# The projection of the turned key-value block as three split passes instead of one full fp32 matmul

### What is the reference?

```
h = einsum('bhid,oi,od->bho', x, weighted_sum, weight)    # x 4 x 512 x 256 x 4
# attention on layernorm(h), 16 heads of 16 channels
q, k = phi(q), phi(k)                                     # phi(t) = exp(-0.5 t*t)
kv = einsum('bhnd,bhne->bhde', k, v)
z = 1.0 / (einsum('bhnd,bhd->bhn', q, k.sum(2)) + 1e-06)
out = einsum('bhnd,bhde,bhn->bhne', q, kv, z)
attn = einsum('bnc,oc->bno', out, proj_w) + proj_b
x = x + gamma * attn
# then an MLP with gelu on rmsnorm(x), and a spectral layer on layernorm(h)
```

### Which lines change?

`kv_proj` takes split operands and runs three passes for each half, all of 256 columns. ScalarE rounds the turned block out of PSUM (`kvt_split`), behind the third `v_copy` of the next batch, and for the last batch behind `xn2_split(0)`; VectorE writes the rest (`kvt_lo_split`) where it made the copy. The weights are split once, `proj_split` on ScalarE behind `c2_hi_split` and `proj_lo_split` on VectorE ahead of `c2_lo_split`. `warm`, `ws_sb` and `neg_b` are now parts of `xn` and `qk`.

```diff
         xn = sb("xn", [P, TT, C])
+        warm = xn[:, 0, 0:P]
...
-        ws_sb = sb("ws_sb", [P, T])
-        m_full = ws_sb[:].rearrange("p (m n) -> p m n", m=CH)
         qk = sb("qk", [P, TT, C])
+        ws_sb = qk[:, PAIR:TT, :].rearrange("p t n -> p (t n)")
+        m_full = ws_sb.rearrange("p (m n) -> p m n", m=CH)
...
+        proj_hi = sb("proj_hi", [P, CH, C], F32R)
+        proj_lo = sb("proj_lo", [P, CH, C], F32R)
...
-        kvt = sb("kvt", [P, CH, P])
-        neg_b = sb("neg_b", [P, T])
+        kvt_hi = sb("kvt_hi", [P, CH, P], F32R)
+        kvt_lo = sb("kvt_lo", [P, CH, P], F32R)
+        neg_b = qk[:, 0:PAIR, :].rearrange("p t n -> p (t n)")
...
             def kv_proj(b):
 
-                pe.wait_ge(kvt_ready, b + 1)
+                pe.wait_ge(kvtlo_ready, b + 1)
                 if b == 0:
-                    pe.wait_ge(proj_scaled, 1)
+                    pe.wait_ge(projlo_ready, 1)
                 for c in range(CH):
-                    mm = nc.tensor.matmul(ps[:, KV_BANK, c * C:(c + 1) * C], kvt[:, c, :], proj[:, c, :],
-                                          start=True, stop=True)
+                    mm = split_mm(ps[:, KV_BANK, c * C:(c + 1) * C], kvt_hi[:, c, :], kvt_lo[:, c, :],
+                                  proj_hi[:, c, :], proj_lo[:, c, :], True, True)
                 mm.then_inc(g_done, 1)
...
+            def kvt_split(b):
+                act.wait_ge(kvt_done, b + 1)
+                if b >= 1:
+                    act.wait_ge(g_done, b)
+                copy(kvt_hi[:].rearrange("p c n -> p (c n)"), ps[:, KV_BANK, 0:C], kvthi_ready)
+
+            def proj_split():
+                act.wait_ge(proj_scaled, 1)
+                copy(proj_hi[:], proj[:], projhi_ready)
...
             c2_hi_split()
+            proj_split()
             for b in range(1, B):
                 for t in range(TT):
                     k_square(b, t)
                     v_copy(b, t)
+                    if t == 2:
+                        kvt_split(b - 1)
                 g_split(b - 1)
...
             xn2_split(0)
+            kvt_split(3)
             square_sum2(1)
...
-            def kvt_out(b):
-                dve.wait_ge(kvt_done, b + 1)
+            def kvt_lo_split(b):
+                dve.wait_ge(kvthi_ready, b + 1)
                 if b >= 1:
                     dve.wait_ge(g_done, b)
-                nc.vector.tensor_copy(kvt[:].rearrange("p c n -> p (c n)"), ps[:, KV_BANK, 0:C]).then_inc(kvt_ready, 1)
+                nc.vector.tensor_tensor(kvt_lo[:].rearrange("p c n -> p (c n)"), ps[:, KV_BANK, 0:C],
+                                        kvt_hi[:].rearrange("p c n -> p (c n)").bitcast(F32),
+                                        ALU.subtract).then_inc(kvtlo_ready, 1)
+
+            def proj_lo_split():
+                dve.wait_ge(projhi_ready, 1)
+                nc.vector.tensor_tensor(proj_lo[:], proj[:], proj_hi[:].bitcast(F32),
+                                        ALU.subtract).then_inc(projlo_ready, 1)
...
             layernorm1(0)
+            proj_lo_split()
             c2_lo_split()
...
                 kv_mask(b - 1)
-                kvt_out(b - 1)
+                kvt_lo_split(b - 1)
                 denominators(b - 1)
                 scale_q(b - 1)
                 if b >= 2:
...
             qz_lo_split(2)
             kv_mask(3)
-            kvt_out(3)
+            kvt_lo_split(3)
             xn2_lo_split(0)
```

More of the change, by code:

```diff
@@ L126, in build @@
         ident = sb("ident", [P, P])
-        warm = sb("warm", [P, P])
         headmask = sb("headmask", [P, P])
         kv_masked = sb("kv_masked", [P, CH, P])
-        kvt = sb("kvt", [P, CH, P])
-        neg_b = sb("neg_b", [P, T])
-        neg_b_sb = neg_b[:].rearrange("p (c n) -> p c n", c=CH)
-        m_parts = neg_b[:].rearrange("p (m c n) -> p m c n", m=CH, c=CH)
+        kvt_hi = sb("kvt_hi", [P, CH, P], F32R)
+        kvt_lo = sb("kvt_lo", [P, CH, P], F32R)
+        neg_b = qk[:, 0:PAIR, :].rearrange("p t n -> p (t n)")
+        neg_b_sb = neg_b.rearrange("p (c n) -> p c n", c=CH)
+        m_parts = neg_b.rearrange("p (m c n) -> p m c n", m=CH, c=CH)
         row_sum = sb("row_sum", [P, 2, CH])
@@ L195, in build @@
             sem(n) for n in ("qkv_done", "ksq_ready", "qsq_ready", "k_ready", "q_ready", "v_ready"))
-        kv_done, kvm_ready, kvt_done, kvt_ready, ksum_spread, qk_ready, densum_ready, den_ready, z_ready, qt_done = (
-            sem(n) for n in ("kv_done", "kvm_ready", "kvt_done", "kvt_ready", "ksum_spread", "qk_ready", "densum_ready",
+        kv_done, kvm_ready, kvt_done, kvthi_ready, kvtlo_ready, projhi_ready, projlo_ready, ksum_spread, qk_ready, densum_ready, den_ready, z_ready, qt_done = (
+            sem(n) for n in ("kv_done", "kvm_ready", "kvt_done", "kvthi_ready", "kvtlo_ready", "projhi_ready", "projlo_ready", "ksum_spread", "qk_ready", "densum_ready",
                              "den_ready", "z_ready", "qt_done"))
@@ L516, in _ @@
             for _ in range(WARM_UP):
-                nc.tensor.matmul(ps[:, DFT_V_BANK, 0:P], warm[:], warm[:], start=True, stop=True)
+                nc.tensor.matmul(ps[:, DFT_V_BANK, 0:P], warm, warm, start=True, stop=True)
             pe.wait_ge(consts_ready, 3)
@@ L881, in constants @@
             def constants():
-                nc.gpsimd.memset(warm[:], 1.0 / C).then_inc(consts_ready, 1)
+                nc.gpsimd.memset(warm, 1.0 / C).then_inc(consts_ready, 1)
                 nc.gpsimd.memset(minus_half[:], -0.5).then_inc(consts_ready, 1)
@@ L954, in wtok_build @@
                 nc.vector.tensor_tensor(wtok[:, d, :].rearrange("p (c o) -> p c o", c=CH),
-                                        ws_sb[:].rearrange("p (c o) -> p c o", c=CH),
+                                        ws_sb.rearrange("p (c o) -> p c o", c=CH),
                                         w_bc[:, d:d + 1, :].to_broadcast([P, CH, C]), ALU.mult).then_inc(wtok_ready, 1)
```

### What does the profiler show before the change?

The page is one execution under the profiler, slowest core; times in us unless marked ns, Lnnn a source line. Parts: engine busy times, 40 slices in busy tenths (PEclk is TensorE's granted clock), DMA queues, the critical chain, the costliest instruction groups (busy, mean ns, idle before and its releaser), DMA issues.

```text
span 198.3 us, 3501 instructions
## 1 busy us (share of the span) xinstructions
PE 186.7 (94%) x1356; PEld 175.0 (88%) x1356; DVE 142.8 (72%) x283; ACT 114.3 (58%) x224; POOL 24.2 (12%) x28
## 2 busy tenths in 40 slices
PE   7789999999999999999999999989999999999960
PEld 7679999999999898999999999858889999999850
DVE  0668947698745555966945969769966985985993
ACT  2367669695523895571676577998677425422100
POOL 3000050503401200000001002020020200200321
PEclk9999999999999999999999999999999999999997
DMA  4956899964000000000000000000000002002032
GB/s 121 404 163 212 231 346 347 358 231 141 0 0 3 0 0 0 3 0 0 0 3 0 0 2 3 2 0 3 0 0 3 0 0 88 21 0 106 0 111 106
DMA packets 5344, 14.91 MB, mean 75 GB/s; under 512 B 720, under 2 KB 1104, under 8 KB 5328
## 3 DMA queue, kind: packets, MB, share of 16 engines
q1 hardware_dynamic: 4896, 14.29, 20.2%
q10 hardware_dynamic: 432, 0.39, 0.9%
HBM read 12.59 MB, written 2.10 MB: 74 GB/s over the span
## 4 chain that ended last, share of the span: by engine, by line
PE 76%; ACT 8%; DVE 5%; issue 4%; DMA 3%; POOL 1%; POOLq 1%; ACTq 0%; DVEq 0%
PE ps L256 16%; PE ps L258 15%; PE ps L257 15%; PE ps L309 5%; PE ps L388 4%; PE ps L390 4%; PE ps L392 4%; PE ps L414 4%; DMA ws_sb<-ws 3%; PE ps L352 2%; PE ps L280 2%; ACT xn_hi L618 2%; PE ps L276 2%; PE ps L287 2%; PE ps L453 1%
## 5 line engine op out<-in xcount | busy, mean ns | idle before, releaser
L618 ACT ACTIVATE xhi_ring<-x_ring 128x512 fp32r<-128x512 f32 (+1 forms) x36 | 27.1, 769 | 6.2 <-DMA x_ring<-x 5.7
L256 PE MATMUL ps<-wtok_hi,xhi_ring 128*128 128x256 f32 x96 | 27.6, 287 | 0.0
L257 PE MATMUL ps<-wtok_hi,xlo_ring 128*128 128x256 f32 x96 | 27.2, 283 | 0.0
L258 PE MATMUL ps<-wtok_lo,xhi_ring 128*128 128x256 f32 x96 | 27.1, 283 | 0.0
L618 ACT ACTIVATE xn_hi<-ps 128x512 fp32r<-128x512 f32 x24 | 13.1, 594 | 15.1 <-PE ps L309 15.1
L751 ACT ACTIVATE x_ring<-ps,vecs 128x512 f32<-128x512 f32 x16 | 10.9, 684 | 15.5 <-PE ps L258 15.5
L257 PEld LDWEIGHTS ps<-wtok_hi,xlo_ring 128*128 128x128 f32 x96 | 18.4, 192 | 0.0
L258 PEld LDWEIGHTS ps<-wtok_lo,xhi_ring 128*128 128x128 f32 x96 | 18.4, 192 | 0.0
L256 PEld LDWEIGHTS ps<-wtok_hi,xhi_ring 128*128 128x128 f32 x96 | 18.4, 192 | 0.0
L1162 DVE TENSOR_TENSOR xlo_ring<-x_ring,xhi_ring 128x512 fp32r<-128x512 f32 x16 | 11.0, 688 | 10.0 <-ACT xhi_ring L618 9.9
L256 PE MATMUL ps<-c_hi,xhi_ring 128*128 128x256 f32 x64 | 18.0, 281 | 0.0
(11 more groups left out here) (140 smaller groups left out, 537.3 us busy)
## 6 DMA issues: line engine op xcount, KB each, us to landing
x_ring<-x SPq DMA_DIRECT2D x15, 512.0 KB, 5.3
out<-h SPq DMA_DIRECT2D x8, 256.0 KB, 2.1
wtok<-conv_w SPq DMA_DIRECT2D x2, 512.0 KB, 4.0
wtok<-qkv_w SPq DMA_DIRECT2D x1, 768.0 KB, 6.8
x_ring<-x SPq DMA_DIRECT2D x2, 256.0 KB, 4.5
k<-freq SPq DMA_DIRECT2D x1, 512.0 KB, 9.1
x_ring<-chan SPq DMA_DIRECT2D x1, 512.0 KB, 4.0
v<-w SPq DMA_DIRECT2D x1, 384.0 KB, 5.8
```

Source lines behind the costliest of these rows:

```text
L256: nc.tensor.matmul(bank_ap, w_hi, m_hi_, start=first, stop=False)
L257: nc.tensor.matmul(bank_ap, w_lo, m_hi_, start=False, stop=False)
L258: return nc.tensor.matmul(bank_ap, w_hi, m_lo_, start=False, stop=last)
L618: nc.scalar.activation(dst, src, ACT.Copy).then_inc(done, 1)
```

### How fast was the old version?

| what | before |
| --- | --- |
| median of 3 runs | 199.96 us |
| profiled execution | 200.0 us, span 198.3 us |
| PE busy | 186.7 us (94%) |
| DVE busy | 142.8 us (72%) |
| ACT busy | 114.3 us (58%) |
| chain that ended last | PE 76%, ACT 8%, DVE 5%, issue 4%, DMA 3% |
| PE clock granted | 0.994 of full speed on the mean |

### Faster or slower?

The edit cost 1.6% of the run time.

The changed kernel took 203.06 us, the median of 4 runs (202.96 to 203.48), against 199.80 us for the kernel before (4 runs): a ratio of 1.0163 with a 95% interval of 1.0143 to 1.0183, so 3.3 us slower.

The account below looks back on a forecast made before the run. It took VectorE's and ScalarE's clock, not TensorE's, to end the waits at q_turn and gelu. Losses of 0.5 + 0.6 + 1.8 + 0.4 = 3.3 us, less about 0.1 us gained, gave +3.2 us: 203.2 us, range 201.4 to 204.6.

Parts of the forecast that it names:

- q_turn is where VectorE's lateness meets TensorE: Attention stage, four repetitions: TensorE's one wait that VectorE nearly ends last, as q_turn needs scale_q and later x1.
- the other way that the prediction named: Slack at q_turn absorbs the subtraction's wait in all repetitions, leaving only the shorter projection: 199.4 us; chance of faster 0.05.
- The 0.75 us delay where ScalarE is up to date: VectorE waits for ScalarE's v copy and the rounding ahead of it, about 0.38 + 0.4 us.
- ScalarE's backlog in the third repetition, 1.8 us: ScalarE's late v copy and rounding start VectorE's subtraction near 108.6 instead of 106.68: 1.9 us later, 1.8 past the slack.
- The slack of 0.14 us in the second and third repetition: Third q_turn: x1 ends at 113.13, q_turn starts at 113.27; this 0.14 us taken as slack, and for the second too.
- The prediction's 0.24 us there: First repetition: scale_q ends at 83.95, q_turn starts at 84.19; taken as slack, leaving 0.5 us of the 0.75 lost.
- The fourth repetition, 0.3 to 0.4 us on ScalarE ahead of gelu: ScalarE's extra work lies ahead of its gelu chain, for which TensorE already waits; counted as 0.4 us lost.
- The gain of 0.15 us for each projection, little of it kept: TensorE's projection falls from 0.86 to 0.71 us, four times 0.15 being 0.6 us; about 0.1 us is kept.
- The side parts fall into gaps: Shared scratch tiles and the split of proj, about 0.6 us on each engine, are expected to fall into gaps.

### Why was the prediction right, and which steps of it were off?

**The cause.** The changed kernel is 3.3 us slower (203.06 against 199.80 us) because VectorE, which used to copy the turned block at once, now waits in its own order for ScalarE to round it, and the denominators, the scaling of q and the sum x1 behind that wait are what TensorE needs next, to turn q. With ScalarE's rounding and this wait alone put into the kernel before, with the old fp32 projection and unsplit weights, it took 203.43 us against 199.86. A repetition is here the time on TensorE from the turning of the key-value block (`kv_turn`) to that of q (`q_turn`) for one batch, and for the last batch to the wait for gelu: each of the four was as long in that kernel as in the changed one within 0.01 us. With VectorE's subtraction moved behind the reduction of the denominators in two repetitions, and nothing else touched, the changed kernel took 200.98 us against 199.89.

**That q_turn is where VectorE's lateness meets TensorE: right.** The list of TensorE's waits before has none there; after, it waited 0.53, 0.80 and 1.96 us in the first three repetitions. So the other way that the prediction named, in which slack at `q_turn` absorbs the wait in all repetitions, did not happen in any. The Trainium skill, "Perfetto Trace Analysis", section "Optimizing Scalar/DVE Operations", speaks of ScalarE and VectorE that are not saturated but cause bubbles on other engines, and advises to break up instructions. This trace agrees on the bubbles, with the two engines busy 58% and 71% of the span; no run here broke one up.

**The 0.75 us delay where ScalarE is up to date: right.** From the start of `kv_turn` to VectorE's first instruction of the denominators it is 0.76 us before (79.40 - 78.64) and 1.51 us after (79.63 - 78.12).

**ScalarE's backlog in the third repetition, 1.8 us: right in kind, 1.91 us measured.** ScalarE comes there late from a normalization, and the rounding stood behind three squares and three v copies. With the rounding moved ahead of two of each, the repetition was 1.09 us shorter.

**The slack of 0.14 us in the second and third repetition: wrong.** That step took the 0.14 us between the end of x1 and the start of q_turn for slack, and so put the second repetition at 0.6 us and the third at 1.8; they lost 0.75 and 1.91 us. The 0.14 us is the hand-over from VectorE to TensorE: it is still there after TensorE had been idle 1.96 us (115.88 to 116.02). In a kernel in which VectorE did the rounding itself, and so was 0.46 us late, both repetitions grew by 0.46 us. The first repetition did have slack: in the same kernel it was 0.46 us late and 0.26 us longer, so 0.20 us. The prediction's 0.24 us there was the whole time from the end of the scaling of q to the start of `q_turn`; less the hand-over of 0.06 us that the changed kernel shows (84.16 to 84.22) it is 0.18.

**The fourth repetition, 0.3 to 0.4 us on ScalarE ahead of gelu: right in kind, a little large.** It measured 0.28 us, and with ScalarE's rounding taken out there it was down to 0.02 us. TensorE's listed wait for gelu stayed at 0.8 us; part of the time surfaced ahead of it, at a matmul that started at 130.31, 0.46 us behind the pass in front of it and not 0.24 as before, just after a gelu of ScalarE had ended (129.58 + 0.68 = 130.26).

**The gain of 0.15 us for each projection, little of it kept: right.** Six split passes take 0.71 us where the fp32 matmuls with the switch behind them took 0.86. But the repetitions are equally long with either, since each ends by a wait for another engine. In the Trainium skill, "FP8 and Floating Point Precision", section "TensorE Precision Notes", true fp32 is four passes; at the 0.12 us of one split pass two such matmuls would be an estimated 0.96 us. The measured times are below that, 0.67 us from their start to that of the next pass (80.47 to 81.14) and 0.86 us with the switch, and the measurement decides. (The account of the kernel before puts the projection alone on unsplit fp32 operands; the product of k and v takes them too, in both kernels.)

**The side parts fall into gaps: right.** With the shared tiles and the split of the weights alone the kernel took 199.86 us, as did the kernel before beside it.

**The sum.** The prediction had 0.5 + 0.6 + 1.8 + 0.4 = 3.3 us lost, 0.1 us of the gain kept, so 3.2. The trace has 0.55 + 0.75 + 1.91 + 0.28 us and 0.05 us between the repetitions, 3.54 us from the first `kv_turn` to the gelu wait, with nothing of the gain kept in it. So the forecast of what the stage loses was 0.34 us too small. The medians are only 3.3 us apart, and in the profiled run of the changed kernel the first `kv_turn` came 0.52 us early. That 203.2 us lies so close to 203.06 is in part luck.

### What carries over to other kernels?

Before an instruction on an in-order engine gets a new producer, list what stands behind it in that engine's stream and who waits for that, not only who reads its result: here the result itself was in time for its reader (TensorE had no listed wait in front of the projection), and the instructions behind it were not. If the result has slack, let its instruction stand behind those that have none; moving one subtraction back in two of four repetitions left 1.1 of the 3.3 us. A small gap between a producer's end and its reader's start, 0.06 and 0.14 us here, may be hand-over and not slack: look whether it is still there when the reader has long been idle.

### What did the runs show of the hardware that I had not expected?

**Behind TensorE's longest wait the clock fell, in one of two profiled runs.** In the changed kernel, TensorE waits nearly 2 us at the third `q_turn`. In the first profiled run, of 202.97 us, the granted clock behind that wait of 1.96 us stayed at 1.00. In the second, of 204.97 us, it fell to half behind a wait of 1.97 us. The windows of the second run: from and to in us, length, then busy us and instructions of PE, PEld, DVE, ACT and POOL, granted clock, DMA share and GB/s:

```profile
114.50:116.50 2.00, 0.03 (x1) 0.07 (x2) 2.00 (x6) 0.63 (x2) 0.00 (x0) 1.00 0.00 0
116.50:119.00 2.50, 2.50 (x17) 2.50 (x18) 2.50 (x6) 1.09 (x2) 0.00 (x0) 0.71 0.03 7
119.00:121.00 2.00, 2.00 (x11) 2.00 (x11) 0.70 (x2) 0.98 (x2) 0.00 (x0) 0.50 0.00 0
121.00:123.00 2.00, 2.00 (x20) 2.00 (x19) 0.49 (x2) 0.91 (x2) 0.00 (x0) 1.00 0.00 0
```

Two narrower windows inside the second row:

```profile
117.00:117.50 0.50, 0.50 (x7) 0.50 (x6) 0.50 (x2) 0.37 (x1) 0.00 (x0) 1.00 0.00 0
117.50:118.00 0.50, 0.50 (x5) 0.50 (x4) 0.50 (x2) 0.50 (x2) 0.00 (x0) 0.57 0.15 33
```

TensorE does almost nothing for 2 us at full clock, then works on at full clock for a microsecond; from about 117.5 us it works at 0.50, the 1.2 GHz level, and is back at 2.4 GHz by 121 us. The 0.71 of the second row is a mean over both levels. From the third `q_turn` to the fourth `kv_turn` it took 6.54 us (116.47 to 123.01) where the other profiled run of the same kernel took 4.98 (116.02 to 121.00): 1.56 us more. The kernel before with the rounding and the wait alone, with a wait of 1.79 us there, kept a granted clock of 1.00 in the windows behind it. So a wait of this length can be followed by a slow stretch and need not be; that the wait is its cause is not shown. The Trainium skill, "TensorE: Matmul & The Clock Gate", section "What's actually happening", has the gate pass either 4 or 8 of 8 pulses; the 0.50 and 1.00 of these windows agree. Another run of that kernel took 204.85 us and has no timeline, so what slowed it stays open.

**Two dependent instructions on VectorE start further apart.** In the kernel in which VectorE rounds for itself, a 256-column copy and the subtraction that waits for its result started 0.46 us apart (78.84 and 79.30), the subtraction and the next product, which does not need it, 0.34 us (79.64). A copy of that size followed by that product is 0.34 us apart too (79.06 and 79.40, in the kernel before). So the instruction that waited for the one ahead of it started 0.12 us later, and that was 0.12 us in each repetition without slack. In the Trainium skill, "VectorE: DVE Perf Modes", section "The DRAIN you can't avoid", a semaphore signalled after each of eight copies adds nothing to one behind the last. What cost time here was not the signal, which the copy of the kernel before gave as well, but the next instruction's wait for it.
